# Extra unread products in the stage gaps, a Gram block by a transpose, and a reordered front

**Profile.** How to read it: one execution, slowest core, us unless ns; L and a number is a source line. 1 busy time by engine, 2 the same in 40 slices (tenths; PEclk the granted TensorE clock), 3 DMA queues, 4 the chain that set the end, 5 groups by cost and what they waited for, 6 DMA issues and landing times.

```text
span 1921.6 us, 30942 instructions
## 1 busy us (share of the span) xinstructions
PE 1790.6 (93%) x11218; PEld 1585.2 (82%) x11218; DVE 1497.3 (78%) x3900; ACT 1070.8 (56%) x1733; POOL 624.1 (32%) x927
## 2 busy tenths in 40 slices
PE   6999999999999999999659995989999499999996
PEld 4878788888888888888659995878988499999996
DVE  5777579899999999999748884789998466666663
ACT  4566734556666666666456662565564255555552
POOL 3112001223443333344614443134534312222333
PEclk9999999999999999999779997999999599999998
DMA  4446231223222222211143422134322212222210
GB/s 151 158 141 200 78 134 65 85 83 111 97 85 82 82 70 81 67 40 38 41 140 129 144 88 88 56 117 138 99 88 76 89 59 81 92 81 80 76 54 20
DMA packets 132607, 176.90 MB, mean 92 GB/s; under 512 B 11486, under 2 KB 115813, under 8 KB 132328
## 3 DMA queue, kind: packets, MB, share of 16 engines
q1 hardware_dynamic: 121704, 159.87, 25.9%
q0 software_dynamic: 10752, 15.06, 2.3%
HBM read 113.25 MB, written 76.51 MB: 99 GB/s over the span
## 4 chain that ended last, share of the span: by engine, by line
PE 86%; DVE 5%; issue 3%; ACT 2%; POOL 2%; DMA 2%; SPq 0%; POOLq 0%; DVEq 0%; ACTq 0%
PE ps L385 77%; PE ps L409 4%; PE ps L701 2%; PE ps L690 1%; POOL d_p L2540 1%; DVE bst L1568 1%; PE ps L462 1%; DMA stage<-in_w 0%; DMA wl_t<-in_Wl2T 0%; DVE rO L2108 0%; DMA d_x<-df 0%; DVE pay L1892 0%; SPq L2735 0%; DMA d_p<-pay,sut 0%; DVE wslotA L1773 0%
## 5 line engine op out<-in xcount | busy, mean ns | idle before, releaser
L385 PE MATMUL ps<-wslotA,fh 128*128 128x256 f32 x1776 | 326.1, 284 | 0.0
L1783 DVE TENSOR_TENSOR fl<-fF,fh 128x512 fp32r<-128x512 f32 x316 | 214.1, 683 | 95.6 <-ACT fF L1163 94.0
L385 PEld LDWEIGHTS ps<-wslotA,fh 128*128 128x128 f32 x1776 | 280.4, 191 | 5.2 <-DVE fl L1783 0.2
L385 PE MATMUL ps<-wslotA,fl 128*128 128x256 f32 x888 | 251.2, 283 | 0.0
L2535 POOL TENSOR_TENSOR smalls<-smalls,powers 128x4 f32<-128x4 f32 x87 | 27.9, 321 | 594.1 <-DVE smalls L1571 593.9
L2540 POOL DMA_INDIRECT d_p<-pay,sut x128 | 154.0, 1203 | 105.5 <-DVE pay L1940 58.3
L385 PE MATMUL ps<-x2h,wslotA 128*128 128x512 f32 x512 | 171.0, 396 | 0.2 <-DVE x2l L1593 0.2
L385 PEld LDWEIGHTS ps<-wslotA,fl 128*128 128x128 f32 x888 | 170.0, 191 | 0.0
L1162 ACT ACTIVATE fh<-ps,b1e 128x512 fp32r<-128x512 f32 x126 | 86.9, 690 | 144.6 <-PE ps L385 127.6
L385 PE MATMUL ps<-wslotB,fh 128*128 128x256 f32 x752 | 137.1, 283 | 0.0
L385 PE MATMUL ps<-eh,wslotB 128*128 128x512 f32 x384 | 127.4, 398 | 4.5 <-DVE el L1964 4.5
(11 more groups left out here) (374 smaller groups left out, 5053.5 us busy)
## 6 DMA issues: line engine op xcount, KB each, us to landing
stage<-in_w SPq DMA_DIRECT2D x16, 1024.0 KB
d_p<-blank SPq DMA_DIRECT2D x24, 528.0 KB, 4.7
pay<-d_p SPq DMA_DIRECT2D x24, 528.0 KB
d_x<-df SPq DMA_DIRECT2D x16, 516.0 KB, 3.4
xA<-d_x SPq DMA_DIRECT2D x16, 516.0 KB
xa<-in_x SPq DMA_DIRECT2D x16, 512.0 KB, 4.8
d_h<-hh SPq DMA_DIRECT2D x16, 512.0 KB, 5.6
d_h<-hl SPq DMA_DIRECT2D x16, 512.0 KB, 2.7
```

What stands on the lines that cost most here:

```text
L385: return pe.matmul(o, a, b, start=start, stop=stop, skip_group_check=True)
L1783: ve.tensor_tensor(dl[:, half(k)], df_[:, half(k)], f32(dh[:, half(k)]), ALU.subtract).then_inc(S["low"], 1)
```

**Starting point.**

- time, median of 3 runs: 1922.48 us (1921.72 to 1923.18)
- the profiled execution: 1923.33 us, span 1921.6 us
- TensorE products busy: 1790.6 us (93%)
- VectorE busy: 1497.3 us (78%)
- ScalarE busy: 1070.8 us (56%)
- GpSimd busy: 624.1 us (32%)

**Task.**

```python
# 1: window attention of 17 keys, and a memory that is trained for one step
kn   = kv / norm(kv)                         # 8192 rows and 8 x 10 fixed slots
kp   = kn @ Wi.T + bi
hdd  = silu(silu(kp @ Wl1.T + bl1) @ Wl2.T + bl2)
diff = hdd @ mem_W.T + mem_b - kp
W_new = (1 - fgate) * mem_W + lrate * 2 / (n * m) * diff.T @ hdd
mo   = (hdd @ W_new.T + mem_b) @ Wo.T + bo   # then a gate, a norm, a silu feed-forward and a norm
# 2: top-1 router over 8 experts (gelu), 512 rows kept for each
# 3: linear attention: q (k.T v) / (q . sum k), then W_out
# 4: top-1 router over 8 experts (relu), 1024 rows kept for each
```

**Modification.**

`unread` issues products of 512 columns into `acc` that nothing reads. It is called in the router gap (a12_h), ahead of the attention and in the last gap (wq_h). The attention's loop is cut two steps short, and these two steps are written out behind it in the same order, with `unread` between. In `prepare`, 24 transposes of the identity stand ahead of the weights' product and 14 behind it. `gram` leaves out the first 128 columns of its lower half, since that block is the transpose of one in the upper half, and `memory(2)` makes it by a transpose, with a copy on VectorE. The first group's rows are loaded ahead of the weights; `Wl2` has its own semaphore; VectorE does `stats1(1)` and `norm1(0)` ahead of `prepare_weights`. A semaphore is saved by merging `cvec` into `prep_dve`.

```diff
@@ -416,6 +416,10 @@
                     pe.wait_ge(u.free, u.before)
                 return u.ap
 
+            def unread(w, n):
+                for _ in range(n):
+                    mm(acc[:, 0:512], w[:, 0, 0:128], w[:, 0, 0:512], True, True)
+
             def evacuated(*key):
                 u = ring.of(*key)
                 pe.wait_ge(u.free, u.before + 1)
...
@@ -423,7 +427,9 @@
 
             def prepare():
                 pe.wait_ge(S["consts"], 1)
-                pe.wait_ge(S["prep_pe"], 48)
+                for _ in range(24):
+                    pe.transpose(acc[:, 0:128], ident, ident)
+                pe.wait_ge(S["prep_pe"], 32)
                 ps = unit("W1P")
                 mm256(ps, wi_v, wl1_v).then_inc(S["mpe"], 1)
                 pe.wait_ge(S["cols"], 48)
...
@@ -432,6 +438,8 @@
                     for c in range(2):
                         t = mm(ps[:, oc:oc + 1], wl1_v[:, c, oc * 128:oc * 128 + 128], bi_c[:, c:c + 1], c == 0, c == 1)
                 t.then_inc(S["mpe"], 1)
+                for _ in range(14):
+                    pe.transpose(acc[:, 0:128], ident, ident)
 
             def t1(g):
                 pe.wait_ge(S["kn"], g + 1)
...
@@ -447,7 +455,7 @@
 
             def h2(g):
                 if g == 0:
-                    pe.wait_ge(S["prep_dve"], 1)
+                    pe.wait_ge(S["prep_dve"], 2)
                 pe.wait_ge(S["fl"], 2 * g + 2)
                 ps = unit("H2", g)
                 for oc in range(2):
...
@@ -471,9 +479,10 @@
                     rh, rl = row_h[g % 2][i // 2], row_l[g % 2][i // 2]
                     o = (i % 2) * 512
                     for c in range(2):
-                        t = three(acc[:, half(c)],
+                        w = slice(o + c * 128, o + 512)
+                        t = three(acc[:, c * 640:c * 512 + 512],
                                   [(rh[:, o + c * 128:o + c * 128 + 128], rl[:, o + c * 128:o + c * 128 + 128],
-                                    rh[:, o:o + 512], rl[:, o:o + 512])], g == 0 and i == 0, g == G - 1 and i == 3)
+                                    rh[:, w], rl[:, w])], g == 0 and i == 0, g == G - 1 and i == 3)
                 t.then_inc(S["gram"], 1)
 
             def memory_slots(n):
...
@@ -504,9 +513,10 @@
                 else:
                     pe.wait_ge(S["sldve"], 4)
                     for c in range(2):
-                        t = three(acc[:, half(c)], [(sl_ll[:, c * 128:c * 128 + 128],
-                                                     sl_ll[:, 256 + c * 128:256 + c * 128 + 128],
-                                                     sl_rows[:, 0:512], sl_rows[:, 512:1024])], False, False)
+                        t = three(acc[:, c * 640:c * 512 + 512], [(sl_ll[:, c * 128:c * 128 + 128],
+                                                                   sl_ll[:, 256 + c * 128:256 + c * 128 + 128],
+                                                                   sl_rows[:, c * 128:512],
+                                                                   sl_rows[:, 512 + c * 128:1024])], False, False)
                     t.then_inc(S["slpe"], 1)
 
 
...
@@ -534,6 +544,7 @@
                     ps = unit("M2")
                     for c in range(2):
                         mm(ps[0:1, c * 128:c * 128 + 128], cols[:, 32 + c:33 + c], ident, True, True)
+                    pe.transpose(ps[:, 256:384], gs[:, 128:256], ident)
                     for c in range(2):
                         for q in range(2):
                             t = pe.transpose(ps[:, 512 + q * 256 + c * 128:512 + q * 256 + c * 128 + 128],
...
@@ -927,12 +938,19 @@
             w2(15, 3)
             logits(0, 13, tT, gwT)
             t_t(0, 14)
+            pe.wait_ge(S["o"], G)
+            unread(a12_h, 3)
             logits(0, 14, tT, gwT)
             prefix(0, 13)
+            unread(a12_h, 20)
             prefix(0, 14)
+            unread(a12_h, 4)
             t_t(0, 15)
+            unread(a12_h, 3)
             logits(0, 15, tT, gwT)
+            unread(a12_h, 4)
             prefix(0, 15)
+            unread(a12_h, 72)
             for n in range(-1, E):
                 if n >= 0:
                     expert_in(n, 0, 0)
...
@@ -942,6 +960,8 @@
                     expert_in(n, 2, 0)
                 if n + 1 < E:
                     e_t(n + 1)
+                if n < 0:
+                    unread(a12_h, 14)
                 if n >= 0:
                     w2(G + n, 0)
                     expert_in(n, 2, 1)
...
@@ -956,7 +976,10 @@
                         w2(G + n, 2)
                         w2(G + n, 3)
             values_folded()
-            for s in range(-1, len(PAIRS) + 2):
+            pe.wait_ge(S["o"], G + E)
+            pe.wait_ge(S["wl"], 2 * USE_QKV + 2)
+            unread(wq_h, 84)
+            for s in range(-1, 8):
                 if s in PAIRS:
                     queries(2 * s)
                 if s - 2 in PAIRS:
...
@@ -997,6 +1020,26 @@
                     state(2 * s + 1, 1)
                 if s + 1 in PAIRS:
                     xl_t(2 * s + 3)
+            prefix(1, 12)
+            att_out(14, 0)
+            att_out(14, 1)
+            t_t(1, 13)
+            att_out(15, 0)
+            att_out(15, 1)
+            logits(1, 13, tTO, wgT)
+            unread(wq_h, 12)
+            t_t(1, 14)
+            prefix(1, 13)
+            unread(wq_h, 2)
+            logits(1, 14, tTO, wgT)
+            unread(wq_h, 4)
+            prefix(1, 14)
+            t_t(1, 15)
+            unread(wq_h, 3)
+            logits(1, 15, tTO, wgT)
+            unread(wq_h, 4)
+            prefix(1, 15)
+            unread(wq_h, 52)
             for n in range(E - 1, 3 * E):
                 if n >= E:
                     expert_in(n, 0, 0)
...
@@ -1006,6 +1049,8 @@
                     w2(G + n, 0)
                 if n + 1 < 3 * E:
                     e_t(n + 1)
+                if n < E:
+                    unread(wq_h, 4)
                 if n >= E:
                     expert_in(n, 2, 0)
                     expert_in(n, 2, 1)
...
@@ -1041,7 +1086,7 @@
                 copy(oner, ones[:, 0:2])
                 act.wait_ge(S["mpe"], 1)
                 copy(w1p_h, two(ring.of("W1P").ap)).then_inc(S["prep_act"], 1)
-                act.wait_ge(S["prep_pe"], 48)
+                act.wait_ge(S["prep_wl2"], 16)
                 copy(wl2_h, wl2_v).then_inc(S["prep_act"], 1)
 
             def k_high(g):
...
@@ -1129,7 +1174,8 @@
                     copy(wg1_h, wg1_v).then_inc(S["mact"], 1)
                 elif n == 1:
                     act.wait_ge(S["gram"], G)
-                    copy(gs, acc).then_inc(S["mact"], 1)
+                    copy(gs[:, 0:512], acc[:, 0:512])
+                    copy(gs[:, 640:1024], acc[:, 640:1024]).then_inc(S["mact"], 1)
                 elif n == 2:
                     u = ring.of("M4")
                     act.wait_ge(S["mpe"], 7)
...
@@ -1727,6 +1773,7 @@
                     u = ring.of("M2")
                     ve.wait_ge(S["mpe"], 5)
                     ve.tensor_copy(mb_row[0:1, 256:512], u.ap[0:1, 0:256])
+                    ve.tensor_copy(gs[:, 512:640], u.ap[:, 256:384])
                     ve.tensor_scalar(g2[:, 0:512], u.ap[:, 512:1024], -1.0, None, ALU.mult).then_inc(u.free, 1)
                 elif n == 4:
                     u = ring.of("M3")
...
@@ -2122,9 +2169,9 @@
 
             prepare()
             stats1(0)
-            prepare_weights()
             stats1(1)
             norm1(0)
+            prepare_weights()
             lows(kl, kh, ring.of("T1", 0), S["kh"], 0)
             stats1(2)
             norm1(1)
...
@@ -2844,14 +2891,14 @@
                 load(b2e[e % 2], io["eb2"][e].partition_broadcast(128), ld_b2[e % 2])
 
 
+            first_x(0)
             square(wi_v, "Wi", S["prep_pe"])
             square(wl1_v, "Wl1T", S["prep_pe"])
-            first_x(0)
             load(cols[:, 0:22], io["cols_c"], S["cols"])
             load(cols[:, 22:23], io["fgate"].partition_broadcast(128), S["cols"])
             load(cols[:, 23:24], io["lrate"].partition_broadcast(128), S["cols"])
             first_x(1)
-            square(wl2_v, "Wl2T", S["prep_pe"])
+            square(wl2_v, "Wl2T", S["prep_wl2"])
             first_x(2)
             sp.wait_ge(S["sldve"], 1)
             load(sl_x[0:10, 0:256], io["P"], S["slP"])
```

More of the change, by code:

```diff
@@ L104, in build @@
         S = {n: sem(n) for n in (
-            "consts", "cvec", "dve", "pool", "cols", "late", "fill", "stage", "stage_b", "whi", "wl",
-            "prep_pe", "prep_act", "prep_dve", "var_a", "rst_a", "kn", "knT", "kh", "h1", "si1", "fl", "h2", "hf",
+            "consts", "dve", "pool", "cols", "late", "fill", "stage", "stage_b", "whi", "wl",
+            "prep_pe", "prep_wl2", "prep_act", "prep_dve", "var_a", "rst_a", "kn", "knT", "kh", "h1", "si1", "fl", "h2", "hf",
```

(8 more changed lines are left out.)

**Effect.** New time over old: 0.9877, so faster.

The changed kernel took 1897.62 us, the median of four runs (1895.90 to 1901.88), against 1922.12 us before in the same comparison: a ratio of 0.9877, 95% interval 0.9862 to 0.9891, or 24.5 us less. The profiled execution is the slowest of the four, 1901.88 us, so its sections add up to 21.5 us.

The account below looks back on a forecast made before the run. TensorE was taken to set the time nearly everywhere, by back-to-back products in the first stage and slow products behind gaps; 8 Gram + 8 front + 16 gaps = 32 us, less 2 for overrun, gave 1892 us, between 1878 and 1908.

Parts of the forecast that it names:

- Gram: First stage: 192 second-half products each lose a quarter of their columns, 10.5 us, of which 8 us counted as gain.
- Front: Start of kernel: first rows not behind the weights, no wait for the third weight, clock up by warm-up transposes; about 8 us.
- The gaps: Router, attention and last gaps: unread products let following products run faster, gaining 4, 4 and 8 us, 2 left for overrun.
- Router gap: Behind the router gap: thirty products take 9.95 us instead of 6.8; with transposes before them, 4 us gain.
- Attention gap: TensorE idles 18.32 us, then twelve products take 5.49 instead of 2.7; with transposes before them, 4 us gain.
- the overrun for which 2 us had been left: In the gaps: unread products may run past their gap, with 2 us left for this in the sum.
- Last gap: Two rounds of logits products take 3.59 us instead of 1.68; with transposes before them, 8 us gain.
- The way to slower: Gaps: if the clock falls anyway, unread products at 450 ns lose 43 us against 16 gained, near 1950 us; slower 0.04.

**Why the prediction was right, and which of its terms were not.**

The forecast was 1892 us, faster, within 1878 to 1908; the kernel took 1897.62 us, 24.5 us less than before where 30 were forecast.

**The main cause.** The 24.5 us are three parts of like size, each shown by a run that takes it back alone: TensorE has fewer Gram columns to work through, the first rows start earlier, and the products behind two of the gaps no longer run at half rate. Without the unread products the kernel took 1907.23 us (8.5 us more by the ratios to the kernel before on the same chip), with the whole Gram block computed again 1904.99 us (7.1 more), with the front of the kernel before put back 1907.69 us (9.2 more). They add up to 24.8 us, so no large overlap shows; that the sum is met so closely is partly luck, as each is uncertain by some 4 us (the two intervals taken together). They sit in different stretches of the trace: the front, the first stage, and the attention and last gaps.

**Gram: forecast 8 us, measured 6.1 in the trace and 7.1 by time.** The reasoning held: TensorE bounds the first stage, and the 24 products that add one group to the block went from 5.48 to 4.91 us, 9.1 us for 16 groups, where 10.5 were estimated from the columns. What is left of it is smaller: TensorE was busy for 7.3 us less in this stage, and it idled 6.1 us instead of 4.8. Part of the lost busy time shows: behind one wait of 2.21 us (2.22 before) the granted clock read 0.78 and 0.80 in two windows of 4 us, where it stood at 1.00 before, and eight transposes there took 1.81 us where their neighbours take 0.87. Such a fall stands once in each of the six traces with the smaller block and in neither of the two with the whole one; why is open.

**Front: forecast 8 us, measured 7.5 in the trace and 9.2 by time; half of the reason was wrong.** The order carries it: the first rows no longer wait behind the weights. Which of its three parts (the loads' order, the third weight's own semaphore, VectorE's order) carries how much was not tested. The warm-up transposes were forecast to have the clock up for the first main products. They don't: those twelve take 5.49 us with the change, 5.40 before; they took 4.53 us in the trace without the 38 transposes and 4.50 to 5.49 in others with them. Without them the kernel takes 1898.57 us, the same within its interval (ratio 0.9874 against 0.9877), and the front ends at 38.49 us against 39.01. They double the rate of the weights' product (1.99 against 3.75 us), which is off the path, and then TensorE idles 2.86 us, does eight transposes, idles 1.57 us more, and meets the main products at half rate. What they speed up on the path, those eight transposes, is worth about 0.7 us there, below what the times can show.

**The gaps: forecast 4, 4 and 8 us less 2, measured 0.8, 2.6 and 4.1 in the trace, and this is the step that failed.** It took what the slow products cost for what the section would gain, as if nothing else ended at the same time: 14 us, where the three stretches gained 7.5 in the trace and the run without unread products lost 8.5. The 8 for the last gap is also about twice what its logits rounds give (two of 3.59 instead of 1.68, 3.8 us); the rest stood for the transposes ahead of the products, with no number.

- *Router gap, 4 forecast.* The unread products do hold the clock, and the first expert's thirty products do run at full rate: 968.91 to 976.0 us. But ScalarE then holds up what follows them. Its timeline after:

```profile
972.51 1.06 ACT L1071 ACTIVATE wslotA<-stage 128x1024 fp32r<-128x1024 f32 x1 [4.91 <-DMA stage<-in_wi]
973.58 1.28 ACT L1208 ACT_TABLE_LOAD   x1
974.88 0.60 ACT L1208 ACTIVATE fh<-ps 128x512 fp32r<-128x512 f32 x1
```

  It waits 4.91 us for the next expert's weight, whose copy stands ahead of the first expert's hidden rows in its program, with a table load of 1.28 us between; the weight's load is issued only at 965.37 us, behind the store of the last rows. So the second layer starts at 978.57 us, and the clock does nothing for it: without any unread products this stretch of the run took 691.74 us, with them 691.45 to 692.74 in the traces whose code is the same here. That such a wait holds back what stands behind it agrees with the Trainium skill, Perfetto Trace Analysis, "Tensor Engine Instruction", which calls ScalarE's queue a strict FIFO. With the load issued 7 us earlier the wait went, but the store beside it grew from 5.76 to 6.80 us and the first products came after 3.2 us of idling at half the clock, 9.86 us for thirty: no gain. With 13 more unread products to fill that idling too they took 7.10 us, and the stretch came down to 690.47 us in that one trace, though the time of the kernel (1897.73 us) doesn't show it. Two limits lay close together, and the change took away the one.
- *Attention gap, 4 forecast.* Here the clock was what ended last. Twelve products went from 5.49 to 3.04 us and the first transposes from 1.94 to 1.04, 3.2 us between the first transpose and the next stage. The 84 unread products take 19.39 us, as forecast about the gap's length; they end at 1177.57 us, half a microsecond after ScalarE has the rows ready, and that is the overrun for which 2 us had been left. The 3.2 us less this half are about the 2.6 measured; without the unread products the section was back at 183.87 us, of 184.54 before and 181.95 after.
- *Last gap, 8 forecast.* The logits rounds were 3.59 us each at half clock, and the forecast took both as path. Without the products the stretch took 76.10 us, as before (76.14). With them it gained 4.1 us in the trace of the changed kernel and in two others, and 5.5 or so in three more. In those three, and in one of the others, the path has left TensorE: GpSimd issues the scatters of the rows one behind the other. Its timeline there, in the trace without warm-up transposes:

```profile
1494.88 0.97 POOL L2583 DMA_INDIRECT d_p<-pay,sut  x1 [0.30 <-issue]
1496.15 0.97 POOL L2583 DMA_INDIRECT d_p<-pay,sut  x1 [0.30 <-issue]
1497.43 0.97 POOL L2583 DMA_INDIRECT d_p<-pay,sut  x1 [0.30 <-issue]
```

  Twelve of them for the last three groups stand from 1481.56 to 1498.40 us, in a row one about every 1.28 us; the last eight of them wait for nothing outside GpSimd, so a faster TensorE would not have moved them. Before, GpSimd waited 2.35 us for the last group's slots between two scatters. In the trace of the changed kernel itself the clock fell once inside the gap: a logits round took 3.01 us, and four unread products with the five short ones behind them stand on the chain ahead of the next group's transposes, 2.05 us together.

**The way to slower did not come.** It needed the unread products at half rate, 450 ns each. They ran at 231 ns (84 in 19.39 us) in the attention gap. The levels are the two that the rows show, 0.50 and 1.00 of the granted clock, with about 430 and 228 ns for 512 columns; the Trainium skill, TensorE: Matmul & The Clock Gate, Part 1, lists the same two states in its table, 1.2 and 2.4 GHz, and the traces agree.

**What stays open.** The profiled execution of the changed kernel is 4 to 6 us slower than its other three runs, of which there is no trace. The sections of the other kernels bound where this can lie (front 2.2 us, middle 1.3, attention 2.0, last gap 1.7 between the traces whose code is the same there), and nothing here shows why they vary. Also the middle of the kernel before, 693.54 us, is one trace, 1.8 us above the kernel without unread products, with the same code in the gap; so the 0.8 us of that stretch is not a gain that can be told from its variation.

**What to carry to other kernels.**

Work that only keeps TensorE's clock up pays where TensorE's first real products behind a gap end last; before pricing it, look for what else ends within a few microseconds (a load that another engine waits for in order, a row of scatters that one engine issues), for that is what the gap falls back to. Price a part of a change by the stretch between two pieces that both chains share, not by the slow products alone. And let the filling end close to the first real product: behind 2.4 us of idling the products came at full rate, behind 3.2 us, in another trace, at half. Where the filling overruns its gap, as by half a microsecond ahead of the attention, that time is lost.

**What the runs showed of the hardware.**

In the first windows of a span the granted clock reads 1.00 while products run at half the rate that they reach later (before, 24 to 27 us: 1.00, with about 430 ns for each product of 512 columns); the durations are what counts there. Transposes of an identity alone brought the rate up: the weights' product behind 24 of them took 1.99 us instead of 3.75. And 2.4 us of idling ahead of the first expert's products left the clock at 1.00 (966.5 to 968.91 us after the change), while 3.2 us, in the trace with the early weight, found it at 0.50. No length of idling that is safe can be read from this: one and the same wait of 2.2 us in the first stage was followed by a fall of the clock in five traces and by none in three.
